# The feed-forward part split between the second and the third sparse product's turns

**Trace summary.** The page is one execution under the profiler, slowest core; times in us unless marked ns, Lnnn a source line. Parts: engine busy times, 40 slices in busy tenths (PEclk is TensorE's granted clock), DMA queues, the critical chain, the costliest instruction groups (busy, mean ns, idle before and its releaser), DMA issues. The chain is left out here.

```text
span 3650.3 us, 64018 instructions
## 1 busy us (share of the span) xinstructions
PE 3079.9 (84%) x22121; PEld 2643.8 (72%) x22121; DVE 1589.3 (44%) x3216; ACT 860.2 (24%) x2187; POOL 1850.1 (51%) x1774
## 2 busy tenths in 40 slices
PE   1835999949999999699999999799999965999930
PEld 1822555539999999699999999688888854999930
DVE  7887777753333333321212222343333345333348
ACT  5302555541111111211111111200000024333333
POOL 1010000027777777456565656477777744566653
PEclk9999999979999999899999999999999987999965
DMA  0022333356565655454545545355555542733352
GB/s 11 1 83 87 143 136 143 136 179 186 182 189 184 186 185 176 137 161 156 162 157 159 160 157 161 124 174 173 173 173 173 173 140 72 249 107 107 107 182 70
DMA packets 275360, 530.59 MB, mean 145 GB/s; under 512 B 45626, under 2 KB 178382, under 8 KB 275236
## 3 DMA queue, kind: packets, MB, share of 16 engines
q1 hardware_dynamic: 178212, 292.76, 23.7%
q0 software_dynamic: 81472, 222.21, 19.8%
q10 hardware_dynamic: 15552, 14.16, 1.8%
HBM read 409.44 MB, written 119.51 MB: 145 GB/s over the span
## 5 line engine op out<-in xcount | busy, mean ns | idle before, releaser
L1231 POOL DMA_INDIRECT prod_rows<-u_rows,cols x1470 | 1486.1, 1011 | 1208.6 <-issue 973.0
L1497 PE MATMUL bank<-prod_parts,prod_adj 128*128 128x256 bf16 x9261 | 1075.6, 273 | 20.5 <-DMA prod_adj<-adjacency 17.2
L1497 PEld LDWEIGHTS bank<-prod_parts,prod_adj 128*128 128x128 bf16 x9261 | 908.3, 99 | 135.7 <-issue 15.9
L1506 PE MATMUL bank<-prod_rows,prod_hot 128*128 128x256 f32 x2940 | 665.7, 382 | 49.4 <-DMA prod_rows<-u_rows,cols 47.0
L1506 PEld LDWEIGHTS bank<-prod_rows,prod_hot 128*128 128x128 f32 x2940 | 552.9, 191 | 131.9 <-issue 29.8
L1399 DVE SCALAR_TENSOR_TENSOR rows_a<-bank,back,prod_term 128x256 f32 (+1 forms) x98 | 47.4, 483 | 774.0 <-PE bank L1506 774.0
L1399 DVE SCALAR_TENSOR_TENSOR rows_b<-bank,back,prod_term 128x256 f32 (+1 forms) x49 | 23.7, 483 | 636.3 <-PE bank L1506 636.3
L1337 DVE TENSOR_TENSOR prod_hot<-locs,iota 128x1280 f32<-128x1280 f32 (+1 forms) x147 | 218.2, 1485 | 3.3 <-issue 2.9
L1977 PEld LDWEIGHTS bank<-expert_col,expert_w_tile 128*128 128x128 f32 x1696 | 199.1, 193 | 5.6 <-issue 3.0
L1977 PE MATMUL bank<-expert_col,expert_w_tile 128*128 128x128 f32 x1696 | 199.8, 276 | 2.1 <-issue 2.1
L1986 PE MATMUL bank<-expert_w,expert_hid_t 128*128 x848 | 200.8, 380 | 0.0
(11 more groups left out here) (375 smaller groups left out, 3823.0 us busy)
## 6 DMA issues: line engine op xcount, KB each, us to landing
prod_adj<-adjacency SPq DMA_DIRECT2D x147, 672.0 KB, 4.2
adjacency<-first_made SPq DMA_DIRECT2D x49, 672.0 KB, 3.0
prod_rows<-u_rows,cols POOLq DMA_INDIRECT x1470
expert_w<-in_L_ffn_w SPq DMA_DIRECT2D x32, 512.0 KB, 7.2
expert_b<-in_L_ffn_b ACTq DMA_DIRECT2D x106, 128.0 KB
term_rows<-first_t_term SPq DMA_DIRECT2D x49, 256.0 KB, 2.0
prod_t_col<-xt_rows SPq DMA_DIRECT2D x98, 128.0 KB, 2.4
prod_term<-term_rows SPq DMA_DIRECT2D x98, 128.0 KB
```

What stands on the lines that cost most here:

```text
L1231: pool.indirect_dma_start(rows[:, t % 2, i, :], None, u_d[k], bass.IndirectOffsetOnAxis(ap=cols[:, t * WIN + i:t * WIN + i + 1], axis=0)). ...
L1497: ins = pe.matmul(bank[6 + h][:, 0:C], adj[:, h, j * P:(j + 1) * P], parts_[:, j, m, :], start=j == 0 and m == 0, stop=False)
L1506: ins = pe.matmul(bank[6 + h][:, 0:C], hot[:, i, :], rows[:, h, i, :], start=False, stop=i == WIN - 1)
```

**Timings so far.**

| what | value |
|---|---|
| time, median of 3 runs | 3657.02 us (3653.79 to 3660.09) |
| profiled execution, its own time | 3652.27 us |
| its span | 3650.3 us |
| TensorE busy, weight loads | 84%, 72% |
| VectorE, ScalarE, GpSimd busy | 44%, 24%, 51% |
| mean granted TensorE clock | 0.957 |
| first feed-forward matmul, last one | 1503.5 us, 2315.3 us |
| first and last matmul of the gate's logits in the third product | 2371.7 us, 2987.5 us |

**Task.**

```python
# _layernorm here: with gain g and bias b, eps 1e-5
msg = msg.reshape(N, L, C) @ Wm                  # m
msg = _layernorm(msg, g1, b1)
h = jnp.concatenate([x, msg], axis=-1) @ W1      # 512 -> 512
h = jax.nn.relu(h) @ W2                          # 512 -> 256, h2
msg = _layernorm(h, g2, b2)
return x + msg

# graph layer, spmm is one sparse product
Tx_1 = spmm(x); out = x @ weight[0] + Tx_1 @ weight[1]
for k in range(2, 4):
    Tx_2 = 2.0 * spmm(Tx_1) - Tx_0
    out = out + Tx_2 @ weight[k]
    Tx_0, Tx_1 = Tx_1, Tx_2
```

**Patch.** The second product makes the feed-forward part of the even tiles only, in its even turns; the third makes that of tile t + 1 in its even turns t, so of the odd tiles. The third product's block gets the weights `w1` and `w2`, the gains, the message and the rows it needs, and it loads `h2` from DRAM for even tiles alone. The norm of even tiles is still measured from statistics kept in the second product; that of an odd tile is measured right after its output, by VectorE steps and a root on ScalarE (`measure_h2`). On ScalarE the copy of the previous tile's columns for the gate stands behind this feed. The walk over the turns (`halves`) leaves two turns ahead of the loop and three behind it, and several buffers become single or are shared.

```diff
+def halves(eng, turn):
+    for t in range(2):
+        turn(t, t, 0)
+    with eng.Fori(1, NT // 2 - 1) as it:
+        turn(it * 2, 0, it)
+        turn(it * 2 + 1, 1, it)
+    for t in range(NT - 3, NT):
+        turn(t, t % 2, t // 2)
...
-        if k == 1:
+        if k:
             w1, w2 = sb("w1", [P, 2 * CK, F2]), sb("w2", [P, FK, C])
...
             # sync engine
-                if k == 1:
-                    sp.dma_start(w1[:, :, :], kpc(v["w1"])).then_inc(w, 16)
-                    sp.dma_start(w2[:, :, :], kpc(v["w2"])).then_inc(w, 16)
+                if k:
                     with nc.allow_non_contiguous_dma(reason="256 values, once"):
-                        sp.dma_start(g1c[:, :], v["g1"].rearrange("(k p) -> p k", p=P)).then_inc(w, 16)
-                        sp.dma_start(b1c[:, :], v["b1"].rearrange("(k p) -> p k", p=P)).then_inc(w, 16)
+                        sp.dma_start(g1c[:, :], v["g1"].rearrange("(k p) -> p k", p=P)).then_inc(S["l3_in"], 16)
+                        sp.dma_start(b1c[:, :], v["b1"].rearrange("(k p) -> p k", p=P)).then_inc(S["l3_in"], 16)
+                    sp.dma_start(w1[:, :, :], kpc(v["w1"])).then_inc(S["l3_in"], 16)
+                    sp.dma_start(w2[:, :, :], kpc(v["w2"])).then_inc(S["l3_in"], 16)
...
+                    if k == 1 and h == 1:
+                        store_h2(t - 1, i)
-                    if k == 2 and loads:
+                    if k == 2 and h == 0 and loads:
                         sp.wait_ge(S["n0"], t + 1)
-                        load_h2(t + 2, h)
+                        load_h2(t + 2)
+                    if k and h == 0 and (not isinstance(t, int) or t + 1 + k < NT):
+                        sp.wait_ge(S["norm"], i + 1)
+                        load_m(t + 1 + k)
+                        sp.wait_ge(S["h"], i + 1)
+                        load_xt(t + 1 + k, 0)
...
             # scalar engine, in feed(t, i)
+                    else:
+                        wait_past(act, S["n0"], t)
+                        act.sem_inc(S["act_turn"], 1)
+                        act.copy(t_h2[:, 1, :], bank[2][:, 0:C]).then_inc(S["kept"], 1)
+                        act.wait_ge(S["h2_var"], i + 1)
+                        act.activation(col(h2_var, t + 1), col(h2_var, t + 1), ACT.Sqrt).then_inc(S["h2_root"], 1)
...
-                def turn(t, h):
-                    if k == 2:
-                        keep_x_col(t)
-                        return
+                def turn(t, h, i):
                     if past(t, 1):
-                        next_rows(t - 1, 1 - h)
+                        if k < 2:
+                            next_rows(t - 1, 1 - h)
+                        else:
+                            keep_x_row(t - 1)
                     if k == 0:
                         attend(t, h)
-                    else:
-                        feed(t, h)
+                    if k and h == 0 and (not isinstance(t, int) or t + k - 1 < NT):
+                        feed(t, i)
+                    if k == 2 and past(t, 1):
+                        keep_x_col(t - 1)
...
             # vector engine
+                def measure_h2(t, i):
+                    n = 0
+                    def step(ins):
+                        nonlocal n
+                        n += 1
+                        ins.then_inc(S["h2_steps"], 1)
+                        dve.wait_ge(S["h2_steps"], i * 9 + n)
+                    m, q, r, st = col(h2_mean, t), col(h2_var, t), col(h2_rstd, t), h2_stat
+                    dve.wait_ge(S["kept"], i + 1)
+                    step(dve.bn_stats(st[:, :], t_h2[:, 1, :]))
+                    step(dve.tensor_tensor(m, st[:, 1:2], st[:, 4:5], ALU.add))
+                    step(dve.tensor_scalar(m, m, 0.5, None, ALU.mult))
+                    step(dve.tensor_tensor(r, st[:, 1:2], st[:, 4:5], ALU.subtract))
+                    step(dve.tensor_tensor(r, r, r, ALU.mult))
+                    step(dve.tensor_scalar(r, r, 0.25, LN_EPS, ALU.mult, ALU.add))
+                    step(dve.tensor_tensor(q, st[:, 2:3], st[:, 5:6], ALU.add))
+                    n += 1
+                    dve.scalar_tensor_tensor(q, q, 1.0 / C, r, ALU.mult, ALU.add).then_inc(S["h2_steps"], 1)
+                    dve.wait_ge(S["h2_steps"], i * 9 + n)
+                    dve.sem_inc(S["h2_var"], 1)
+                    dve.wait_ge(S["h2_root"], i + 1)
+                    dve.sem_inc(S["h2_end"], 1)
+                    step(dve.reciprocal(r, q))
...
+                    if k and h == 1 and (not isinstance(t, int) or t + k < NT):
+                        normalize(t + k, i + 1)
                     know(t, h)
...
+                    if k == 2:
+                        if past(t, 1):
                             measure(t - 1)
+                        if h == 0 and (not isinstance(t, int) or t + 1 < NT):
+                            measure_h2(t + 1, i)
                     finish(t, h)
...
             # tensor engine
-                def turn1(t, h):
-
-                    pe.wait_ge(S["norm"], t + 1)
-                    wait_past(pe, S["ntc"], t * 2)
+                def fed_dense(t, h, i):
+
+                    if h or isinstance(t, int) and t + k > NT:
+                        dense(t, h, 0, KD)
+                        return
+                    pe.wait_ge(S["norm"], i + 1)
+                    wait_past(pe, S["ntc"], i * 2)
                     turned(bank[0], t_row).then_inc(S["nt"], 1)
                     dense(t, h, 0, 7)
...
+                def turn1(t, h, i):
+                    fed_dense(t, h, i)
                     gathered(t, h)
...
-                def turn2(t, h):
-
-                    dense(t, h, 0, KD)
+                def turn2(t, h, i):
+                    fed_dense(t, h, i)
                     if past(t, 1):
                         turn_x(t - 1)
                     gathered(t, h)
                     if past(t, 1):
                         gate(t - 1)
-                pe.wait_ge(S["w_in"], 64 if k else 32)
-                turns(pe, (turn0, turn1, turn2)[k])
+                pe.wait_ge(S["w_in"] if k != 1 else S["l3_in"], 64 if k else 32)
+                if k == 2:
+                    pe.wait_ge(S["l3_in"], 64)
+                halves(pe, (turn0, turn1, turn2)[k])
```

More of the change, by code:

```diff
@@ L1060, in product_block @@
         if k < 2:
+            extra = sb("extra", [P, C])
             u_row = sb("u_row", [P, 2, C])
-            t_col = sb("t_col", [P, 2, CK, P])
-            t_row = sb("t_row", [P, C])
-            t_mt = sb("t_mt", [P, CK, P])
             t_out = sb("t_out", [P, 2, C])
+        t_col = sb("t_col", [P, 2 if k == 0 else 1, CK, P])
+        t_row = sb("t_row", [P, C])
+        t_mt = sb("t_mt", [P, CK, P])
         if k == 0:
@@ L1068, in product_block @@
             t_exp, t_q, t_den = sb("t_exp", [P, C]), sb("t_q", [P, C]), sb("t_den", [P, 2, HEADS])
-        if k == 1:
+        if k:
             w1, w2 = sb("w1", [P, 2 * CK, F2]), sb("w2", [P, FK, C])
             g1c, b1c = sb("g1c", [P, CK]), sb("b1c", [P, CK])
-            m_in = sb("m_in", [P, 2, C])
+            m_in = sb("m_in", [P, C])
             t_hid = sb("t_hid", [P, FK, P])
@@ L1075, in product_block @@
             t_h2 = sb("t_h2", [P, 2, C])
-            t_n = sb("t_n", [P, 2, C])
+            t_n = sb("t_n", [P, C])
             gain = sb("gain", [P, C])
-            bias = sb("bias", [P, 2, C])
+            bias = sb("bias", [P, C])
             wgate = sb("wgate", [P, CK, NE])
@@ L1081, in product_block @@
             x_col = sb("x_col", [P, CK, P])
+            h2_stat = sb("h2_stat", [P, 6])
+            h2_mean, h2_var, h2_rstd = sb("h2_mean", [P, NT]), var, sb("h2_rstd", [P, NT])
+            extra = flat(x_col)
         S = {n: sem(n) for n in ("w_in u_by_act u_by_dve first_out0 first_out1 u_out0 u_out1 p0 p1 p2 p3 adj0 adj1 gathered0 gathered1 hot_made dense chunked "
@@ L1087, in product_block @@
             S.update({n: sem(n) for n in "q qmin qexp qdone att z msg mt mtc m".split()})
-        if k == 1:
-            S.update({n: sem(n) for n in "m_in0 m_in1 norm nt ntc h hc o".split()})
+        if k:
+            S.update({n: sem(n) for n in "l3_in m_in norm nt ntc h hc o".split()})
         if k == 2:
-            S.update({n: sem(n) for n in "h2_in0 h2_in1 n0 n1 n2 n3 x_rowed xt xtc lg lgc".split()})
+            S.update({n: sem(n) for n in "h2_in n0 n1 n2 n3 x_rowed xt xtc lg lgc h2_steps h2_var h2_root h2_end".split()})
         rowtile = lambda d, t: d.rearrange("(t p) c -> t p c", p=P)[ds(t, 1)].rearrange("a p c -> (a p) c")
@@ L1134, in _ @@
                     sp.dma_start(wm[:, :, :], kpc(v["wm"])).then_inc(w, 16)
[L1135 to L1137 removed]
+                if k:
                     with nc.allow_non_contiguous_dma(reason="256 values, once"):
[L1139 to L1140 removed]
+                        sp.dma_start(g1c[:, :], v["g1"].rearrange("(k p) -> p k", p=P)).then_inc(S["l3_in"], 16)
```

(169 more changed lines are left out.)

1 line of the change is left out of this document (removed).

**Effect.** Run time went down by 1.2%.

| | before | after |
|---|---|---|
| time, median | 3658.17 us (3653.79 to 3660.09, 4 runs) | 3611.09 us (3608.92 to 3616.33, 4 runs) |
| profiled execution, its span | 3650.3 us | 3614.5 us |

The ratio after to before is 0.9875, 95% interval 0.9858 to 0.9892: 47 us off, 4 us from the predicted 3615 us and inside the range.

What follows compares the result with a forecast made beforehand. TensorE was taken to bound the second product and the gather queue the third, until fed pairs there become TensorE-bound. The terms -132 + 82 + 8 = -42 us gave 3615 us, range 3598 to 3640.

Steps and rivals of the forecast that it cites:

- The second product, foretold 132 us off: Second product: the feed-forward part, 5.5 us of TensorE, leaves 24 turns, 24 x 5.5 = 132 us off, nearly all gained.
- The gathers of two tiles: Second product: they take 26.0 us against 27.7 us of TensorE a pair, and two buffers let the queue run ahead.
- The third product's turns, foretold 82 us more: Third product: a pair grows from 26.1 us, set by gathers, to 29.5 us, set by TensorE: 24 x 3.4 = 82 us.
- The unfed share: Third product: TensorE fills 12.0 us of a 13.0 us turn, which leaves 1.0 us a turn idle.
- The start, foretold 8 us more: Third product's start: it waits for the feed-forward weights and runs its first feed while the parts are made, about 8 us.
- The chain of the norm as the way to a slower time: Third product's fed turns: output to root delays the gate's column copy, over 2 us each, giving 3668 us; chance of slower 0.07.

**Why the prediction was right, and what in it was off.**

**The main cause.** The change gains because TensorE was the limit in the second sparse product, where it was busy in 780 of 780 us, and not in the third, where gathers issued back to back by GpSimd held a turn at 13.0 to 13.2 us and TensorE waited for their rows once a turn, 39.4 us in 500. Feeding 24 tiles fewer took 132.4 us off the second product's turns; the same work put into the third cost 68.1 us in its turns. With the feed left out of the third product alone the whole kernel took 3536.95 us against 3611.09, and its turns were back from 692.6 to 623.6 us, 69.0 us for the 23 feeds that lie in them, so of the 5.6 us that a feed adds to a turn of TensorE only 3.0 us were paid. And in the kernel before, 1.2 us of matmuls added to every turn of the third product left the time where it was, 3655.21 us against 3658.41: TensorE did have that much time to spare. The Trainium skill, Perfetto Trace Analysis, section Optimization Strategy, says that a kernel whose most-contended engine changes over time may gain when its regimes are interleaved. This case agrees: with 24 feeds moved out of the product where TensorE was full into the one where it waited, the 132.4 us off stand against 68.1 us on.

**The second product, foretold 132 us off: right.** 24 pairs of turns lose 5.5 us each: a pair went from 2 x 16.7 = 33.4 us to 16.8 + 11.1 = 27.9 us (foretold 27.7). The gathers of two tiles, foretold at 26.0 us a pair, did not get in the way although an unfed turn, 11.1 us, is shorter than the gathers of one tile. The gathers run ahead during the fed turn and then wait for a buffer. In the timeline of after (POOL is GpSimd):

```profile
1804.03 7.04 PE L1575 MATMUL bank<-prod_parts,prod_adj 128*128 128x256 bf16 x63
...
1804.46 0.94 POOL L1260 DMA_INDIRECT prod_rows<-u_rows,cols  x1 [2.62 <-PE bank L1584]
...
1810.90 4.48 PE L1584 MATMUL bank<-prod_rows,prod_hot 128*128 128x256 f32 x20
...
1815.22 0.38 PE L1594 MATMUL bank<-ident,prod_t_row 128*128 128x128 f32 x2
```

The unfed turn goes from dense blocks to gathered matmuls to the next turn's transposes without a gap, and the gather's wait of 2.62 us, where any two gathers are 0.30 us apart, is about the slack left in a pair.

**The third product's turns, foretold 82 us more: mis-sized, 68 us.** The mechanism held (a pair set by the gathers at 26.1 us became one set by TensorE), but the pair takes 29.1 us, not 29.5. The unfed share was read as 12.0 us a turn from TensorE's busy time in a stretch with gaps. Busy time there counts the group ahead of a gap to its end, while without a gap the next group starts before that end. A turn of the third product before, then an unfed one after:

```profile
2590.49 7.04 PE L1497 MATMUL bank<-prod_parts,prod_adj 128*128 128x256 bf16 x63
2597.37 0.38 PE L1516 MATMUL bank<-ident,prod_x_row 128*128 128x128 f32 x2
2598.72 4.55 PE L1506 MATMUL bank<-prod_rows,prod_hot 128*128 128x256 f32 x20 [0.96 <-DMA prod_rows<-u_rows,cols]
```

```profile
2484.89 7.04 PE L1575 MATMUL bank<-prod_parts,prod_adj 128*128 128x256 bf16 x63
2491.76 0.38 PE L1594 MATMUL bank<-ident,prod_x_row 128*128 128x128 f32 x2
2491.98 4.48 PE L1584 MATMUL bank<-prod_rows,prod_hot 128*128 128x256 f32 x20
...
2496.66 0.41 PE L1594 MATMUL bank<-ident,prod_t_row 128*128 128x128 f32 x2
```

The transposes count 0.38 us ahead of the gap and take 0.22 us where the next group follows. From start to start the unfed turn is 11.8 us (2484.89 to 2496.66), so TensorE had 1.3 us idle in a turn before and not the 1.0 us foretold; two such turns with a feed of 5.6 us (foretold 5.5) make the 29.1. That is about 9 of the 14 us (23 x 0.4). Another 3.4 us is that 82 us counted 24 feeds, of which the first lies in the product's start and not in these turns.

**The start, foretold 8 us more: mis-sized, 22 us.** From the second product's last tile to the third's first it took 18.8 us longer, and the second product's own start 3.4 us longer, which was not foreseen. The 8 us had been worked out from the 6 us in which the feed-forward weights land. With the feed left out of the third product, its start was 9.8 us longer than before: loads put ahead of the first adjacency tile, and a block entry in which the first load is issued 5.8 us behind the last tile instead of 4.6. Loading the weights behind the first adjacency tiles took 3.8 us of the start off. The other 9.0 us are the first turn's feed itself: TensorE stands for 11.4 us behind ScalarE, which makes all the parts first, and then runs the hidden layer in 6.2 us at a granted clock of 0.54 where a settled turn takes 3.6 us at 1.00. The second product's start has the same in both kernels (12.5 us behind ScalarE and 5.6 us of hidden layer before, 12.4 and 6.3 us after), so a feed split over two products pays for a first turn twice. The Trainium skill, Trainium Architecture — The Big Picture, section The five engines, in one table, gives TensorE 1.2 GHz cold and 2.4 GHz after sustained work. The granted clocks of 0.54 and 1.00 agree with the two levels.

Both the second and the third product's blocks are entered 1.2 us later, and the stores that close the block ahead differ. SyncE's lines (SPq) at the first product's end, whose last tile was finished at 1470.42 before and 1472.22 after:

```profile
1471.58 0.33 SPq L1164 DMA_DIRECT2D u_rows<-prod_u_row  x1
1471.95 0.43 SPq L1169 DMA_DIRECT2D m_rows<-prod_t_out  x1
1475.03 0.39 SPq L1136 DMA_DIRECT2D prod_w<-in_L_mix_W  x1
```

```profile
1473.38 0.33 SPq L1179 DMA_DIRECT2D u_rows<-prod_u_row  x1
1475.12 0.33 SPq L1184 DMA_DIRECT2D m_rows<-prod_t_out  x1
1478.01 0.39 SPq L1152 DMA_DIRECT2D prod_g1c<-in_L_mix_g  x1
```

The kernel before issues both stores and then waits for them; the changed one waits until the first has landed before it issues the second, 1.7 us behind the first instead of 0.4. That this order is what costs the 1.2 us was not tried, nor what delays the second product's start besides.

That the sum came out is luck in part: the surplus of 14 us at the starts and the shortfall of 14 us in the third product's turns cancel. In the traces the time from the first product's first tile to the third's last is 42.1 us shorter, as foretold, and the medians differ by 47 us.

**The chain of the norm as the way to a slower time: it did not come.** Per-tile steps on VectorE and the root on ScalarE end 3.4 us ahead of the gate's product that stands behind them. Without these steps the kernel took 3611.75 us, the same within its interval, and the third product's turns 692.6 us in both.

**What to carry to other kernels.**

Where a program runs like loops one after the other, read for each of them which engine ends last; work that one loop pays in full may cost about half in another (here 3.0 of 5.6 us), if the idle engine there is the one that the work needs. Price the idle time by starts in the timeline, or by adding dummy work of that size, since a busy share with gaps in it overstated the engine's load here (12.0 us a turn for 11.8). Price the new first turn by itself: what is loaded and prepared ahead of a loop grows with what the loop takes over, and here nothing hid it (22 us).

**What was not expected of the hardware.**

The kernel before with 1.2 us more of matmuls in each turn of the third product showed TensorE busy in 500.00 of 500 us and took no longer (ratio 0.9993, 0.9984 to 1.0003): read the other way round, taking 1.2 us a turn off a TensorE that reads as full gained nothing, because the gathers of a turn were as long. The first feed's hidden layer took 6.2 us at a granted clock of 0.54, 1.7 times its 3.6 us in a settled turn, after an idle stretch of 11.4 us.
